# Carrying unfinished post-attention work of one block into the next in a fused attention and channel-mix kernel

## The chip, the cores and the metric

The kernel runs on the 8 cores of one Trainium2 chip. Each core computes two of the 16 sequences, with no exchange between cores. The metric is the device time of the slowest core in microseconds (us).

## What is computed

```python
# x: 16 sequences x 2048 positions x 1024 channels; layer 0
x = x + attn(layernorm(x))      # 16 heads of 64
x = x + ffn(layernorm(x))

# attn
q, k, v = split((x @ w_in.T + b_in).reshape(b, l, h, -1))
att = softmax(einsum('blhd,bmhd->blmh', q, k) / 8, axis=2)
opt = einsum('blmh,blhd->blhd', att, v)      # v at position l: only the row sums of att enter
out = opt @ w_out.T + b_out

# ffn
x_prev = x shifted by one position
xr = mu_r * x + (1 - mu_r) * x_prev
xk = mu_k * x + (1 - mu_k) * x_prev
out = sigmoid(xr @ W_r.T) * (square(relu(xk @ W_k.T)) @ W_v.T)
```

## The kernel before

Channels lie on partitions and positions along the free axis. One function, `walk`, runs once per engine and emits that engine's instructions in program order; waits on semaphores come out of counters that all five walks share. So the order of the calls in Python is the order of each engine's queue.

For each of the core's two sequences: x is loaded in bf16 into `qb`; a layer norm fills `ln`; then the q and k projections run (L348) with the attention tiles of block 0 between them. A **block** is 512 positions; there are four. A **tile** (`emit_tile`) is four matmuls of 64 rows (L438) into two of three PSUM buffers `sg`, and two exps of 128x1024 on ScalarE (L456), each of which also sums its rows. A block has 64 tiles: 4 groups of 128 positions, 8 head pairs, 2 halves of the keys.

The work behind a block's row sums is `gen_post(b)`, a generator that yields the cost of what it has just emitted, in units of one matmul of 128x512:
- alpha: VectorE waits for the exps emitted so far, then sums and normalizes (L486 to L492; yield 6), TensorE transposes (L504; yield 6);
- V: 8 groups of 8 matmuls (L533) and a broadcast matmul (L544), yield 9 each; Wo: 8 groups (L581), yield 8 each;
- the mark: `yield -1`;
- statistics (L614, L634; yield 16), layer norm, difference and mixing, nearly all VectorE (L642 to L731; yields of 1, seven of them);
- K: 8 groups (L749), yield 8 each;
- eight pairs R and F. R is 8 matmuls with W_r (L788), yield 8. F is 8 matmuls with W_v (L800), and with it are emitted the sigmoid on ScalarE (L812, L815, L817: exp, ln, exp), the product on VectorE (L825), the residual (L831) and the store; yield 8.

R and F use the two halves of one PSUM buffer `pacc` in turn; R of a pair takes the half that the product (L825) of the pair before has read. Weights come in quarters through three buffers of `wbuf`, loaded by POOL's queue (L155) as soon as the last reader of the buffer is known. R and F take a quarter each per two pairs.

The loop at the end of a sequence's code sets the order. `gen_attn(b)` emits one tile and yields 4. After each tile, `carry`, the post work of the block before, is advanced while its cost times 20 is below (tile cost - 8) times 27; both counts start at 0 in each block. Behind the block's last tile, what is left of `carry` is emitted at once, and `gen_post(b)` becomes the new `carry`. Block 0 has no tiles here, since they ran among the projections. After block 3 in the first sequence, `carry` is advanced up to the mark, and the rest follows after the layer norm of the second sequence. In the second sequence all of it is emitted at once.

Of the kernel before, what the change touches and what calls it, by code (L numbers as in the profile page):

```python
# [6 lines left out]

F32 = mybir.dt.float32
BF16 = mybir.dt.bfloat16
# [6 lines left out]
NBLK = 4  # L16
# [46 lines left out]
def build_program():  # L63
# [77 lines left out]
    def walk(en, engs):  # L141
# [74 lines left out]
        carry = None  # L216
# [10 lines left out]
        for s in range(NSEQ):  # L227
            sq = s * (8 + NBLK * 20)
# [4 lines left out]
                lambda g, s=s: g.dma_start(  # L233
                    bass.AP(qb, 0, [[16384, 128], [2048, 8], [1, 2048]]),
                    bass.AP(x_cm, s * C * T, [[2048, 128], [128 * 2048, 8], [1, 2048]])),
# [83 lines left out]
            if carry is not None:  # L319
# [4 lines left out]
                carry = None  # L324
# [148 lines left out]
            def gen_attn(b, kc_done):  # L473
                for lci in range(4):
                    lc = b * 4 + lci
                    for p in range(NCH):
                        for mh in range(2):
                            emit_tile(p, lc, mh)
                            yield 4

            def gen_post(b, qbase, si):
# [120 lines left out]
                        xr_issue(si, b, do + 2, (do + 2) % 2)  # L602
                    yield 8

                yield -1
                xbv = w.op("vector", lambda e: e.tensor_copy(
                    ar1[:, 0:4096], x1[:, :]), inc="v_dn")
                last_ar1_reader_v = xbv
# [238 lines left out]
            for b in range(NBLK):  # L847
                a_cost = 0
                b_cost = 0
                if b > 0:  # L850
                    ga = gen_attn(b, kc_done)
                    for c in ga:
                        a_cost += c
                        while carry is not None and b_cost * 20 < max(0, a_cost - 8) * 27:
                            try:
                                b_cost += next(carry)
                            except StopIteration:
                                carry = None
                if carry is not None:
                    for _ in carry:  # L860
                        pass
                if b == NBLK - 1:
                    att_last_t = w.cnt["t_mm"]
                carry = gen_post(b, sq + 8 + b * 20, s)
            if s == NSEQ - 1:
                for _ in carry:
                    pass
                carry = None
            else:
                for c in carry:  # L870
                    if c == -1:
                        break
                ln_free_t = w.cnt["t_mm"]
                ln_free_v = w.cnt["v_dn"]
# [5 lines left out]
    @block.tensor  # L880
    def _(e):
        walk("tensor", {"tensor": e})

    @block.vector
    def _(e):
        walk("vector", {"vector": e})

    @block.scalar
    def _(e):
        walk("scalar", {"scalar": e})  # L890
# [86 lines left out]
```

How the kernel before makes its waits and increments, by code:

```python
    def wait(self, engine, sem, val):  # L38
        if val is None or val <= 0:
            return
        if self.en == engine:
            key = sem
            if self.hw.get(key, 0) >= val:
                return
            self.hw[key] = val
            self.eng[engine].wait_ge(self.sems[sem], val)
# [3 lines left out]
    def op(self, engine, fn, inc=None, inc_amt=1, lag=0):  # L50
        own = self.OWN.get(engine)
        if own is not None:
            self.wait(engine, own, self.cnt[own] - lag)
        if self.en == engine:
            inst = fn(self.eng[engine])
            if inc is not None:
                inst.then_inc(self.sems[inc], inc_amt)
        if inc is not None:
            self.cnt[inc] += inc_amt
        return self.cnt[inc] if inc is not None else None
```

## Time and profile before

| what | us |
|---|---|
| timed runs, median (lowest, highest) | 2414.92 (2406.67, 2423.16), 2 runs |
| profiled execution | 2404.39 |
| its span, slowest core | 2402.8 (all cores 2392.5 to 2402.8) |
| mean granted TensorE clock, share of full speed | 0.796 to 0.804 |
| ScalarE, VectorE, TensorE matmul busy | 1249.6, 770.5, 1402.9 |

The profile is of one execution, taken on the slowest core. PE is TensorE's matmuls, PEld its weight loads, DVE VectorE, ACT ScalarE, POOL GpSimd, SP SyncE. A granted clock of 1.0 is 2.4 GHz, 0.5 is 1.2 GHz. "Idle before" names what ended an engine's idle time in front of an instruction.

### The profile page before, as it was taken

The page shows a single profiled execution, that of the slowest core. Times are in us where ns is not written, and L with a number is a line of the kernel's source. Part 1 is how long each engine was busy: PE and PEld are TensorE (multiplying, and loading weights), DVE is VectorE, ACT ScalarE, POOL GpSimd, SP SyncE. Part 2 cuts the span into 40 slices and gives each one's busy share as a digit, 9 for nine tenths or more (in the row PEclk, how much of TensorE's full clock was granted, in tenths as well). Part 3 has the DMA queues.
Part 4 walks back from the last instruction along what each step waited for, and adds up shares of the span by engine and source line. Part 5 has one row for each costly group of instructions (what it writes and reads, how often), then busy time and mean ns, then how long its engine had stood idle before and what let it go on. Part 6 is the DMA issues. An engine that isn't in the chain of part 4 may idle for free.

```text
span 2402.8 us, 22298 instructions; the slowest of 8 cores (2392.5 to 2402.8 us)
## 1 busy us (share of the span) xinstructions
PE 1402.9 (58%) x5984; PEld 454.6 (19%) x5984; DVE 770.5 (32%) x1500; ACT 1249.6 (52%) x2369; POOL 95.1 (4%) x182
## 2 busy tenths in 40 slices
PE   1467675646636673762236667765567376646635
PEld 0122221112212221221012222211122022212212
DVE  1711111351252236132771111114412622351362
ACT  0055557747847773810002655576588387747002
POOL 0000000000000000000000000000000000000000
PEclk9667776978968896887569777778789698878868
DMA  6011110423423441356015111113244144323514
GB/s 107 1 18 18 18 18 18 79 35 82 79 50 62 90 95 18 75 96 127 0 27 112 28 18 18 18 27 71 40 98 89 21 80 88 79 36 83 107 34 100
DMA packets 46873, 135.82 MB, mean 57 GB/s; under 512 B 5648, under 2 KB 5776, under 8 KB 46752
## 3 DMA queue, kind: packets, MB, share of 16 engines
q0 software_dynamic: 27424, 100.67, 25.1%
q1 hardware_dynamic: 19328, 33.72, 4.2%
q8 instruction: 53, 0.87, 0.1%
q14 instruction: 68, 0.56, 0.1%
HBM read 218.26 MB, written 16.78 MB: 98 GB/s over the span
## 4 chain that ended last, share of the span: by engine, by line
PE 45%; issue 18%; DVE 17%; DMA 10%; ACT 9%; DVEq 1%; ACTq 1%; POOL 0%; SPq 0%; POOLq 0%
PE sg L438 11%; PE pacc L348 10%; PE pacc L788 6%; PE pacc L533 6%; ACT e_scr L456 6%; PE pacc L749 5%; DMA xr_stage<-x_cm 5%; DMA qb<-x_cm 3%; DVE ar L716 2%; DVE ar L702 2%; DMA wbuf<-wpk 2%; PE pacc L800 1%; PE pacc L581 1%; ACT rt_scr L815 1%; PE pacc L614 1%
## 5 line engine op out<-in xcount | busy, mean ns | idle before, releaser
L456 ACT ACTIVATE e_scr<-sg 128x1024 bf16<-128x1024 f32 x1024 | 1034.9, 1019 | 421.2 <-PE sg L438 420.2
L438 PE MATMUL sg<-kb,qb 64*128 64x512 bf16 x2048 | 376.8, 450 | 436.9 <-ACT e_scr L456 436.9
L749 PE MATMUL pacc<-ar,wbuf 128*128 128x512 bf16 x512 | 133.8, 411 | 238.0 <-DVE prevc L731 238.0
L348 PE MATMUL pacc<-ln,wbuf 128*128 128x512 bf16 x1024 | 236.6, 396 | 8.6 <-DVE qb L391 6.9
L456 ACT ACTIVATION_READ_ACCUMULATOR e_scr<-sg 128x1 f32 x1024 | 205.5, 201 | 0.0
L438 PEld LDWEIGHTS sg<-kb,qb 64*128 64x128 bf16 x2048 | 68.8, 97 | 710.2 <-issue 710.2
L155 POOL DMA_DIRECT2D wbuf<-wpk x176 | 93.1, 531 | 2290.6 <-PE sg L438 1067.8
L788 PE MATMUL pacc<-ar,wbuf 128*128 128x512 bf16 x512 | 162.6, 475 | 31.6 <-DVE t_s L825 18.8
L533 PE MATMUL pacc<-ln,wbuf 128*128 128x512 bf16 x512 | 138.0, 418 | 39.4 <-DVE opt L561 37.5
L800 PE MATMUL pacc<-ar,wbuf 128*128 128x512 bf16 x512 | 128.0, 395 | 17.7 <-DMA wbuf<-wpk 17.3
L812 ACT ACTIVATE rt_scr<-pacc 128x512 f32<-128x512 f32 x64 | 38.2, 597 | 188.7 <-PE pacc L788 188.7
L581 PE MATMUL pacc<-opt,wbuf 128*128 128x512 bf16 x512 | 122.9, 388 | 15.5 <-DVE x L593 12.5
L348 PEld LDWEIGHTS pacc<-ln,wbuf 128*128 128x128 bf16 x1024 | 102.8, 101 | 144.5 <-issue 34.1
L391 DVE TENSOR_SCALAR qb<-pacc,bqkv_sb 128x512 bf16<-128x512 f32 x32 | 24.0, 751 | 303.4 <-PE pacc L348 303.4
L289 ACT ACTIVATE var_s<-var_s,eps_sb 128x512 f32<-128x512 f32 x8 | 5.8, 721 | 198.7 <-DVE var_s L286 198.7
L749 PEld LDWEIGHTS pacc<-ar,wbuf 128*128 128x128 bf16 x512 | 48.1, 103 | 322.4 <-issue 283.4
L553 DVE TENSOR_SCALAR v_scr<-pacc,bqkv_sb 128x512 bf16<-128x512 f32 x64 | 48.1, 751 | 179.8 <-PE pacc L533 179.8
L593 DVE SCALAR_TENSOR_TENSOR x<-pacc,bo_sb,xr_stage 128x512 f32<-128x512 f32 x64 | 47.6, 750 | 172.9 <-DMA xr_stage<-x_cm 94.4
L825 DVE TENSOR_TENSOR t_s<-pacc,rt_scr 128x512 f32<-128x512 f32 x32 | 22.1, 692 | 227.0 <-ACT rt_scr L817 179.7
L825 DVE TENSOR_TENSOR mean_s<-pacc,rt_scr 128x512 f32<-128x512 f32 x32 | 22.1, 692 | 202.3 <-ACT rt_scr L817 185.5
L788 PEld LDWEIGHTS pacc<-ar,wbuf 128*128 128x128 bf16 x512 | 53.0, 113 | 129.9 <-issue 101.6
L533 PEld LDWEIGHTS pacc<-ln,wbuf 128*128 128x128 bf16 x512 | 48.9, 104 | 125.4 <-issue 88.3
(77 smaller groups left out, 1062.8 us busy)
## 6 DMA issues: line engine op xcount, KB each, us to landing
wbuf<-wpk POOLq DMA_DIRECT2D x176, 512.0 KB, 5.9
xr_stage<-x_cm SPq DMA_DIRECT2D x64, 256.0 KB, 5.9
out_cm<-out_stage SPq DMA_DIRECT2D x64, 256.0 KB, 4.7
qb<-x_cm POOLq DMA_DIRECT2D x2, 4096.0 KB, 36.0
ident_sb<-ident_in SPq DMA_DIRECT2D x1, 64.0 KB, 3.1
ones_sb<-ones_in SPq DMA_DIRECT2D x1, 32.0 KB, 1.8
indic_sb<-indic_in SPq DMA_DIRECT2D x1, 32.0 KB, 6.1
bqkv_sb<-bqkv SPq DMA_DIRECT2D x1, 12.0 KB, 10.9
```

The costliest lines, as they stand in the source:

```text
L155: lambda g, slot=slot, src_q=src_q: g.dma_start(wbuf[:, slot * 2048:(slot + 1) * 2048], wpk[src_q, :, :]),
L348: lambda e, gq=gq, dcl=dcl, cc=cc, tt=tt, half=half: e.matmul(PA(half), wtile(gq, dcl, cc), ln[:, cc * 2048 + tt * 512: cc * 2048 + (tt + ...
L438: lambda e, p=p, lc=lc, mh=mh, n=n, r0=r0, g=g: e.matmul(sgs[g][:, n * 512:(n + 1) * 512], qb[r0:r0 + 64, p * 2048 + lc * 128: p * 2048 + ...
L456: lambda e, ab=ab, col=col, g=g, zt=zt: e.activation(e_scr[:, ab * 1024:(ab + 1) * 1024], sgs[g][:, :], AF.Exp, scale=float(SCALE), accum_ ...
L533: lambda e, gq=gq, dcl=dcl, cc=cc, b=b, pa=pa: e.matmul(PA(pa), wtile(gq, dcl, cc), ln[:, cc * 2048 + b * 512: cc * 2048 + (b + 1) * 512], ...
L553: lambda e, dv=dv, pa=pa, vsl=vsl: e.tensor_scalar(v_scr[:, vsl:vsl + 512], PA(pa), bqkv_sb[:, 16 + dv:17 + dv], 0.0, op0=OP.add, op1=OP.add),
L581: lambda e, gq=gq, dcl=dcl, dv=dv, pa=pa: e.matmul(PA(pa), wtile(gq, dcl, dv), opt[:, dv * 512:(dv + 1) * 512], start=(dv == 0), stop=(dv ...
L702: lambda e, c0=c0, dd0=dd0, cc=cc: e.scalar_tensor_tensor(bass.AP(ar1, 12288 + cc * 512 + 1, [[16384, 128], [1, 511]]), bass.AP(ar1, dd0 + ...
L716: lambda e, c0=c0, dd0=dd0, cc=cc: e.scalar_tensor_tensor(bass.AP(ar6, cc * 512 + 1, [[4096, 128], [1, 511]]), bass.AP(ar1, dd0 + 1, [[163 ...
L749: lambda e, gq=gq, dcl=dcl, cc=cc, pa=pa: e.matmul(PA(pa), wtile(gq, dcl, cc), ar6[:, cc * 512:(cc + 1) * 512], start=(cc == 0), stop=(cc ...
L788: lambda e, gqr=gqr, dcl=dcl, cc=cc, pfr=pfr: e.matmul(PA(pfr), wtile(gqr, dcl, cc), ar1[:, 12288 + cc * 512: 12288 + (cc + 1) * 512], sta ...
L800: lambda e, gqv=gqv, dcl=dcl, cc=cc, pff=pff: e.matmul(PA(pff), wtile(gqv, dcl, cc), ar1[:, 8192 + cc * 512: 8192 + (cc + 1) * 512], start ...
```

## The change

The remainder of `carry` is no longer emitted behind the last tile of a block. It is put in front of the next block's post work, and both are advanced as one. The mark now carries the block's number (-1 to -4), negative values are no longer added to the cost, and the first sequence's loop stops at the mark of block 3.

```diff
+from itertools import chain
...
-                yield -1
+                yield -1 - b
...
                         while carry is not None and b_cost * 20 < max(0, a_cost - 8) * 27:
                             try:
-                                b_cost += next(carry)
+                                v = next(carry)
+                                if v >= 0:
+                                    b_cost += v
                             except StopIteration:
                                 carry = None
-                if carry is not None:
-                    for _ in carry:
-                        pass
                 if b == NBLK - 1:
                     att_last_t = w.cnt["t_mm"]
-                carry = gen_post(b, sq + 8 + b * 20, s)
+                ng = gen_post(b, sq + 8 + b * 20, s)
+                carry = ng if carry is None else chain(carry, ng)
             if s == NSEQ - 1:
...
                 for c in carry:
-                    if c == -1:
+                    if c == -1 - (NBLK - 1):
                         break
```

## Rows read from the trace of the kernel before

**Rows 1.** The head of the page.

```profile
span 2402.8 us, 22298 instructions; the slowest of 8 cores (2392.5 to 2402.8 us)
```

**Rows 2.** Costliest groups: line, engine, tile; busy, mean ns; idle before and its releaser.

```profile
L456 ACT ACTIVATE e_scr<-sg 128x1024 bf16<-128x1024 f32 x1024 | 1034.9, 1019 | 421.2 <-PE sg L438 420.2
...
L749 PE MATMUL pacc<-ar,wbuf 128*128 128x512 bf16 x512 | 133.8, 411 | 238.0 <-DVE prevc L731 238.0
```

**Rows 3.** Table of stretches, columns in its first line, of block 2 and 1283.7 on.

```profile
core 3: us, PE busy (x) PEld busy (x) DVE busy (x) ACT busy (x) POOL busy (x), PEclk, DMA share, GB/s
612.70:680.00 67.30, 49.14 (x238) 15.72 (x236) 18.94 (x25) 52.31 (x101) 4.22 (x8) 0.96 0.47 90
681.00:725.00 44.00, 9.75 (x33) 2.50 (x34) 30.46 (x73) 10.27 (x20) 0.00 (x0) 0.58 0.02 5
...
753.50:809.90 56.40, 38.64 (x171) 11.81 (x170) 8.30 (x12) 47.50 (x91) 3.17 (x6) 0.88 0.35 71
813.30:820.40 7.10, 5.42 (x25) 2.18 (x24) 1.38 (x2) 3.15 (x6) 0.00 (x0) 1.00 0.48 126
1283.70:1313.00 29.30, 18.29 (x73) 6.92 (x71) 5.54 (x8) 8.95 (x15) 2.11 (x4) 0.93 0.52 108
```

**Rows 4.** Timeline (start, duration, engine, line), R/F pairs beside tiles in block 2.

```profile
781.09 0.61 PE L438 MATMUL sg<-kb,qb 64*128 64x512 bf16 x4 [2.95 <-ACT e_scr L456]
...
789.41 1.04 PE L438 MATMUL sg<-kb,qb 64*128 64x512 bf16 x4 [2.97 <-ACT e_scr L456]
...
800.08 3.36 PE L788 MATMUL pacc<-ar,wbuf 128*128 128x512 bf16 x8
...
803.37 0.61 PE L438 MATMUL sg<-kb,qb 64*128 64x512 bf16 x4
...
804.13 1.02 ACT L456 ACTIVATE e_scr<-sg 128x1024 bf16<-128x1024 f32 x1 [1.75 <-PE sg L438]
...
806.14 0.60 ACT L812 ACTIVATE rt_scr<-pacc 128x512 f32<-128x512 f32 x1
...
807.55 0.63 ACT L817 ACTIVATE rt_scr<-rt_scr 128x512 f32<-128x512 f32 x1
...
808.42 0.69 DVE L825 TENSOR_TENSOR mean_s<-pacc,rt_scr 128x512 f32<-128x512 f32 x1 [8.47 <-ACT rt_scr L817]
...
809.32 0.61 PE L438 MATMUL sg<-kb,qb 64*128 64x512 bf16 x4 [2.97 <-ACT e_scr L456]
```

**Rows 5.** Timeline, TensorE: last tile of block 1, first F drained, first tile of block 2.

```profile
591.15 0.78 PE L438 MATMUL sg<-kb,qb 64*128 64x512 bf16 x4 [2.97 <-ACT e_scr L456]
...
595.84 1.89 PE L800 MATMUL pacc<-ar,wbuf 128*128 128x512 bf16 x8 [0.61 <-DMA wbuf<-wpk]
...
602.39 0.61 PE L438 MATMUL sg<-kb,qb 64*128 64x512 bf16 x4
```

**Rows 6.** Timeline, VectorE and TensorE: alpha and the first two V groups of block 2.

```profile
609.40 0.23 DVE L486 TENSOR_TENSOR alpha_sb<-z_sb 128x64 f32<-128x64 f32 x1 [4.47 <-ACT e_scr L456]
...
612.70 3.18 PE L533 MATMUL pacc<-ln,wbuf 128*128 128x512 bf16 x8
...
617.74 1.89 PE L533 MATMUL pacc<-ln,wbuf 128*128 128x512 bf16 x8 [1.01 <-DVE opt L561]
```

**Rows 7.** Timeline, TensorE, block 3: the tile after R3, and the last F drained.

```profile
1001.40 0.60 PE L438 MATMUL sg<-kb,qb 64*128 64x512 bf16 x4
...
1036.10 1.89 PE L800 MATMUL pacc<-ar,wbuf 128*128 128x512 bf16 x8
```

**Rows 8.** Timeline, TensorE and POOL: F3, weight loads, F4 and F7 with no tiles beside.

```profile
1283.67 2.23 PE L800 MATMUL pacc<-ar,wbuf 128*128 128x512 bf16 x8
...
1286.44 1.05 POOL L155 DMA_DIRECT2D wbuf<-wpk  x2 [14.63 <-PE pacc L800]
...
1291.89 3.21 PE L800 MATMUL pacc<-ar,wbuf 128*128 128x512 bf16 x8 [2.76 <-DMA wbuf<-wpk]
...
1310.97 1.89 PE L800 MATMUL pacc<-ar,wbuf 128*128 128x512 bf16 x8
```

## Prediction

> **What bounds the kernel now.** I read the page's head and its costliest groups first [rows 1, 2]. No engine is full: ScalarE's exps are the largest piece, 1034.9 us busy, and still they sit 420 us behind TensorE. So nothing is bound as a whole, and the time must be read stage by stage. The table of stretches does that for block 2 of the first sequence [rows 3]. From 612.7 (first V group) to 680 the attention tiles run beside V and Wo; ScalarE is busy 52.3 of 67.3 us. From 681 to 725 VectorE computes layer norm and mixing and TensorE is busy 9.7 of 44 us: its first K matmul waits for that, 238.0 us over 8 blocks [rows 2]. From 753.5 to 809.9 come the R/F pairs (r matmuls, then Wfv matmuls) beside tiles: six cycles in 56.4 us, 9.4 each. From 813.3 to 820.4 the rest of the post work is drained alone, with ScalarE busy 3.15 of 7.1 us. This last stretch is what the change removes from the middle of a sequence.
>
> **The change part by part.** I write t0 to t63 for the 64 tiles of a block, and R0, F0 to R7, F7 for the pairs of one post block. Counting the yields by the loop's own rule gives the order exactly.
>
> Before, every block with tiles ends with R6 after t63 and then drains F6, R7, F7: 24 matmuls of 128x512. Three times per sequence.
>
> After, block 1 still ends with R6 at t63. Block 2 takes F6, R7, F7 at t2, t3, t4, has its alpha step at t6 and V0 at t8, and ends with F4 at t63. Block 3 takes R5 to F7 between t2 and t9, alpha at t10, V0 at t13, and ends with R3 at t63. What is left, F3 to F7, is 72 matmuls in one drain. The same 72 as before, and no instruction, byte or buffer is added. So the first-order gain is nothing: the work outside the tiles stays, it is only gathered. What decides is how each order packs.
>
> The unit prices. Two exps of a tile take 2.0 us (1019 ns each) [rows 2]. A sigmoid is three ScalarE operations, 806.14 to 808.18, 2.05 us [rows 4]. ScalarE takes them in order, and they are issued with F, so behind the exps of the tile that F follows. The next R needs the PSUM half that VectorE empties after the sigmoid: 0.24 us wait, 0.69 us on VectorE and about 0.25 us to R, so 1.2 us after the sigmoid's end. R is 1.9 us at 2.4 GHz and 3.36 us where the granted clock has fallen to 1.2 GHz [rows 4]. The next tile's matmuls reach ScalarE 0.75 us after they start (803.37 to 804.13).
>
> Now the order. Before, the R/F pairs run [t R][t F][t]: a tile's exps stand between the sigmoid and the tile with R, so ScalarE has two tiles (4 us) of work while R waits and runs. That cycle is 8.3 us with a fast R (781.09 to 789.41) and 9.9 with a slow one (the tile before R at 800.08 to the tile at 809.32); the mean of 9.4 says that some 0.65 of them were slow [rows 3, 4]. After, the budget starts block 2 with 24 units of old work, and the count falls so that all pairs of block 2 run [t R][t][t F]: the sigmoid ends directly before the tile with R. ScalarE then has only that tile, 2.0 us, while sigmoid to R (1.2), R (1.83) and the next tile (0.75) take 3.8 us: a stall of 1.8 us, or 3.7 with a slow R and slow tile. With 0.65 of the pairs slow that is 3.0; I take 3.1, since TensorE idles more. A cycle is then 6.0 + 2.05 + 3.1 = 11.15 us.
>
> Per sequence:
> - Start of block 2. Before, t63's matmuls to V0 took 612.70 - 591.15 = 21.55 us [rows 5, 6]. After: 2.9 us to the end of t63's exps (0.9 to reach ScalarE, 2.0), seven tiles (t0 to t6) 14.0, two sigmoids 4.1, one stall 3.1, end of the exps that alpha waits for to V0 3.5 (alpha starts at 609.40, V0 at 612.70): 27.6. That is +6.1, with four tiles more done.
> - V0 to R0 of block 2: 41 tiles in both. Five tiles instead of four fall into VectorE's long stretch, where ScalarE is idle anyway; the tile saved elsewhere is worth about 2 us: -2.0. At nothing, if that tile was hidden.
> - R0 to the end of block 2. Before, 753.5 to 820.43, the drain included: 66.9 [rows 3, 5]. After: four cycles of 11.15 = 44.6, and R4 to the end of t63's exps 7.9: 52.5. That is -14.4.
> - Start of block 3. Before, t0 to V0, 602.39 to 612.70 in the like place: 10.3. After: eleven tiles 22.0, sigmoids 4 to 7 8.2, stalls 3.1 + 3.1 + 1.0, alpha to V0 3.5: 40.9. That is +30.6, with nine tiles more done.
> - V0 to R3 of block 3: 50 tiles and four tiles in VectorE's stretch in both: 0.
> - End. Before, from the tile after R3 (1001.40) to the end of the last F (1036.10 + 1.89): 36.6 [rows 7]. After, F3 to F7 alone. The rows of the post block that runs with no tiles show exactly these: 1283.67 to 1312.86, 29.2 us [rows 8]. -7.4.
>
> The sum is 6.1 - 2.0 - 14.4 + 30.6 - 7.4 = +12.9 us per sequence, +25.8 for two. The profiled execution took 2404.4 us (span 2402.8), so 2430. The two timed runs before were 2406.7 and 2423.2, median 2414.9; the profiled one agrees with the lower.
>
> Bounds. With every R fast (stall 1.8) the sum is about +1.6 per sequence, with every R slow and the hidden tile worth nothing about +20: 2407 to 2445.
>
> The end drain has a price that the small drains barely pay. Only three weight buffers exist, so the next Wfv quarter is requested when F3 ends and F4 starts at 1291.89, 5.45 us after the request at 1286.44 and 8.2 us after F3 started; it waits 2.76 us for the load [rows 8]. In the first small drain the same wait was 0.61 us, as two tiles lay between [rows 5]. The Trainium skill, "DMA: Bandwidth & Descriptors", section "Anatomy of one DMA — SWDGE (gpsimd) path", fits a load as 2.0 us plus bytes over 436 GB/s, an estimate of 3.2 us for 512 KB; by it F4 and F6 would wait 0.5 us each, and the total would be about 9 us less. The trace's 5.45 us disagrees and decides.
>
> **The rivals.**
> (1) The order of the pairs costs nothing: the stall is swallowed by TensorE's slack, and a cycle stays 9.4. For it: TensorE is busy only 38.6 of 56.4 us there [rows 3]. Against it: the stall is ScalarE's, and it waits 1.75 us for tiles even now [rows 4]. Seven stalls at 1.75 less are 12 us per sequence: 2406.
> (2) The middle drains really vanish: 6.6 us (595.84 to 602.39) and 7.1 us, ScalarE half idle in the second [rows 3, 5], and what falls out at the end costs matmuls only, 48 x 1.9 / 8 = 11.4 us, with the 2 us of the hidden tile. That is -4.3 per sequence: 2396. Against it: in the like long stretch TensorE is busy only 18.3 of 29.3 us [rows 3], and the displaced R/F work slows the tiles beside it. The Trainium skill, "Perfetto Trace Analysis", section "Optimization Strategy", says that regimes bound by different engines gain from being interleaved; read on the middle drains alone it predicts this case. The work that is taken out of the tiles at the end stands against it.
> (3) Slower by over 2%: TensorE's clock does not come back after the joint. V0 is slow (3.18 us) behind the bare tiles and V1 fast (1.89) [rows 6]; the drain may be what wakes it, with clock 1.00 [rows 3]. If V, Wo and K ran at 1.2 GHz in blocks 2 and 3, 24 groups x 1.3 us x 4 = 125 us: 2555. It passes 2% from about 26 of the 96 groups on. Against it: the stretch from 612.7 to 680 holds 0.96 although it begins slow.
>
> **How the numbers follow.** The forecast, with its bounds 2407 to 2445, has 0.64; (1) 0.20; (2) 0.11; (3) 0.05. The predicted time is 2430. The range takes in (1) and most of (2): 2394 to 2450. Over 2% faster or slower, about what a measurement of this kernel can tell from no change, means under 2367 or over 2463. Of (2) I leave 0.02 for a gain beyond its sum; (3) is the only slow case. Faster 0.02, same 0.93, slower 0.05.
>
> **What would show it.** Right: no TensorE stretch without tiles between blocks 1 and 2 and between 2 and 3; one drain of about 29 us after block 3's tiles, with two waits of near 2.8 us for weights; R-to-R cycles near 11 us in block 2 and near 9.4 in blocks 1 and 3; V0 of block 2 about 27 us after t63. Wrong: cycles of 9.4 in block 2 (rival 1), a granted clock of 0.5 through V and Wo (rival 3), or fewer waits in the end drain.

## The result and the profile after

The changed kernel takes 2448.56 us (median of 11 runs, 2435.01 to 2531.06), the kernel before 2410.93 (10 runs, 2402.82 to 2495.6). The ratio is 1.014, 95% interval 1.0107 to 1.0173: slower, by about 34 us, and within 2%. Where a few runs of either kernel lie far above the rest, the ratio leaves them out. The forecast was +25.8 us, a ratio of 1.011.

The head of the changed kernel's page, and its groups that answer to [rows 1, 2] and to the R and F matmuls. All lines are one higher than before.

```profile
span 2439.6 us, 22310 instructions; the slowest of 8 cores (2422.0 to 2439.6 us)
...
L457 ACT ACTIVATE e_scr<-sg 128x1024 bf16<-128x1024 f32 x1024 | 1036.1, 1021 | 443.2 <-PE sg L439 442.2
...
L750 PE MATMUL pacc<-ar,wbuf 128*128 128x512 bf16 x512 | 139.2, 424 | 231.0 <-DVE prevc L732 230.9
...
L789 PE MATMUL pacc<-ar,wbuf 128*128 128x512 bf16 x512 | 158.5, 465 | 81.5 <-ACT e_scr L457 41.9
```

The F group from the list of groups of the same kernel, with all releasers:

```profile
L801 PE MATMUL pacc<-ar,wbuf 128*128 128x512 bf16 x512 | 138.0, 418 | 29.0 <-DMA wbuf<-wpk 29.0
```

And the R and F groups on the page of the kernel before:

```profile
L788 PE MATMUL pacc<-ar,wbuf 128*128 128x512 bf16 x512 | 162.6, 475 | 31.6 <-DVE t_s L825 18.8
...
L800 PE MATMUL pacc<-ar,wbuf 128*128 128x512 bf16 x512 | 128.0, 395 | 17.7 <-DMA wbuf<-wpk 17.3
```

The work is the same: the page of either kernel counts 5984 matmuls, 1500 instructions on VectorE, 2369 on ScalarE and 182 on GpSimd. What grew is idle time: TensorE ahead of R from 31.6 to 81.5 us, ahead of F for weights from 17.3 to 29.0, and ScalarE ahead of exps from 421.2 to 443.2. The wait ahead of K, which is VectorE's long stretch, is no longer than before (238.0 to 231.0).

The table of stretches of the changed kernel: V to statistics in block 2, four R/F cycles in block 2, a piece at the start of block 3, and the long drain.

```profile
core 6: us, PE busy (x) PEld busy (x) DVE busy (x) ACT busy (x) POOL busy (x), PEclk, DMA share, GB/s
619.90:686.00 66.10, 48.06 (x237) 15.32 (x236) 18.88 (x25) 54.13 (x104) 4.23 (x8) 0.96 0.51 95
760.10:802.50 42.40, 25.70 (x112) 7.76 (x113) 4.99 (x8) 31.85 (x62) 2.11 (x4) 0.87 0.29 57
823.00:830.00 7.00, 4.06 (x12) 1.09 (x12) 1.39 (x2) 3.52 (x7) 0.23 (x1) 0.76 0.70 108
1023.70:1051.70 28.00, 16.65 (x73) 6.52 (x71) 5.54 (x8) 8.80 (x15) 2.11 (x4) 1.00 0.55 112
```

Against [rows 3]: V and Wo of block 2 are unchanged at a granted clock of 0.96. In block 3 they have 0.98 before and after, and K went from 0.95 to 0.90 in block 2 and from 0.90 to 0.85 in block 3. That is far from 0.5, so rival (3) is out. The R/F cycles take 42.4 / 4 = 10.6 us at a granted clock of 0.87, where before they took 9.4 at 0.88. It is not the clock that makes them longer. The long drain takes 28.0 us on this core, TensorE busy in 16.65 of them.

One cycle of block 2 in the changed kernel, on TensorE, ScalarE and VectorE:

```profile
792.69 1.89 PE L789 MATMUL pacc<-ar,wbuf 128*128 128x512 bf16 x8 [3.01 <-ACT e_scr L457]
794.51 0.61 PE L439 MATMUL sg<-kb,qb 64*128 64x512 bf16 x4
795.26 1.02 ACT L457 ACTIVATE e_scr<-sg 128x1024 bf16<-128x1024 f32 x1 [1.75 <-PE sg L439]
...
796.52 0.61 PE L439 MATMUL sg<-kb,qb 64*128 64x512 bf16 x4 [1.41 <-ACT e_scr L457]
797.06 1.90 PE L801 MATMUL pacc<-ar,wbuf 128*128 128x512 bf16 x8
...
799.27 0.61 ACT L813 ACTIVATE rt_scr<-pacc 128x512 f32<-128x512 f32 x1
...
801.56 0.69 DVE L826 TENSOR_TENSOR mean_s<-pacc,rt_scr 128x512 f32<-128x512 f32 x1 [8.33 <-ACT rt_scr L818]
...
802.50 1.44 PE L789 MATMUL pacc<-ar,wbuf 128*128 128x512 bf16 x3 [3.00 <-ACT e_scr L457]
```

R has ended at 794.6, but its sigmoid starts only at 799.27, behind the exps of two tiles. The product follows at 801.56, ends at 802.25, and the next R starts at 802.50. The line names the exps as what R waited for; by the times it is the product on VectorE. While R waits and runs, ScalarE has one tile's exps to do and then idles; the row at 795.26 shows this for the R at 792.69, 1.75 us. The Trainium skill, "TensorE: Matmul & The Clock Gate", section "Architectural detail: the array is 16× 32×32, not 1× 128×128", calls ScalarE's queue strictly first in, first out, and this agrees.

The long drain after block 3's tiles, TensorE and POOL:

```profile
1023.70 1.89 PE L801 MATMUL pacc<-ar,wbuf 128*128 128x512 bf16 x8
1026.13 1.06 POOL L156 DMA_DIRECT2D wbuf<-wpk  x2 [18.22 <-PE pacc L801]
1027.29 1.89 PE L789 MATMUL pacc<-ar,wbuf 128*128 128x512 bf16 x8 [1.70 <-DVE mean_s L826]
1032.21 1.89 PE L801 MATMUL pacc<-ar,wbuf 128*128 128x512 bf16 x8 [3.03 <-DMA wbuf<-wpk]
...
1045.09 1.89 PE L801 MATMUL pacc<-ar,wbuf 128*128 128x512 bf16 x8 [2.73 <-DMA wbuf<-wpk]
```

There are two waits for weights here, 3.03 and 2.73 us, as in [rows 8]. This core's drain is a short one. Over the six cores of the table below, F3 to F7 take 30.6 us in sequence 1 (28.0 to 36.8) and 32.5 in sequence 2 (28.7 to 35.6), and the waits for weights in them lie between 2.2 and 4.9 us.

To set the steps of the sum against both traces, I took the starts of the V0 and R0 groups of every post block and averaged them over cores 0, 1, 3, 5, 6 and 7. In the traces of cores 2 and 4 some matmul records are missing. Within one step the six cores spread by 1 to 8 us.

| from, to | before, seq. 1 / 2 | after | difference | forecast |
|---|---|---|---|---|
| V0 to R0, block 1 | 140.0 / 138.2 | 141.2 / 140.7 | +1.2 / +2.5 | 0 |
| R0 of block 1 to V0 of block 2 | 77.8 / 76.3 | 85.7 / 84.4 | +7.9 / +8.0 | +6.1 |
| V0 to R0, block 2 | 139.2 / 138.9 | 138.8 / 137.8 | -0.4 / -1.1 | -2.0 |
| R0 of block 2 to V0 of block 3 | 76.9 / 76.9 | 93.7 / 95.0 | +16.8 / +18.1 | +16.2 |
| V0 to R0, block 3 | 138.5 / 138.3 | 138.2 / 135.2 | -0.3 / -3.0 | 0 |
| R0 of block 3 to V0 of the last post block | 71.9 / 71.8 | 65.7 / 67.9 | -6.2 / -3.9 | -7.4 |
| sum | 644.3 / 640.5 | 663.3 / 661.0 | +19.0 / +20.6 | +12.9 |

These steps add up to +39.5 us. The rest of the kernel took 6.4 us less in the changed kernel's profiled execution: 1.4 before the first V0, 0.9 between the sequences, 4.2 behind the last V0. What made this rest shorter is not shown.

### The profile page after: what moved, and what is told of

It is laid out like the page before. It is cut to its first block, busy times and chain, and to the rows that moved or that the text cites. A ratio compares the mean times of both kernels' runs of the same rounds, so it can differ in the third digit from the quotient of the medians.

```text
span 2439.6 us, 22310 instructions; the slowest of 8 cores (2422.0 to 2439.6 us)
## 1 busy us (share of the span) xinstructions
PE 1411.3 (58%) x5984; PEld 455.8 (19%) x5984; DVE 770.0 (32%) x1500; ACT 1251.7 (51%) x2369; POOL 95.2 (4%) x182
## 4 chain that ended last, share of the span: by engine, by line
PE 45%; issue 19%; DVE 17%; ACT 9%; DMA 9%; DVEq 1%; ACTq 1%; POOL 0%; SPq 0%; POOLq 0%
PE sg L439 11%; PE pacc L349 9%; ACT e_scr L457 6%; PE pacc L789 6%; PE pacc L750 6%; PE pacc L534 5%; DMA xr_stage<-x_cm 4%; DMA qb<-x_cm 3%; PE pacc L582 2%; DMA wbuf<-wpk 2%; PE pacc L801 2%; DVE ar L717 2%; DVE ar L703 2%; ACT rt_scr L816 1%; PE pacc L615 1%
## 5 line engine op out<-in xcount | busy, mean ns | idle before, releaser
L457 ACT ACTIVATE e_scr<-sg 128x1024 bf16<-128x1024 f32 x1024 | 1036.1, 1021 | 443.2 <-PE sg L439 442.2
L439 PE MATMUL sg<-kb,qb 64*128 64x512 bf16 x2048 | 381.8, 455 | 417.0 <-ACT e_scr L457 417.0
L750 PE MATMUL pacc<-ar,wbuf 128*128 128x512 bf16 x512 | 139.2, 424 | 231.0 <-DVE prevc L732 230.9
L349 PE MATMUL pacc<-ln,wbuf 128*128 128x512 bf16 x1024 | 235.7, 394 | 8.8 <-DVE qb L392 6.8
L789 PE MATMUL pacc<-ar,wbuf 128*128 128x512 bf16 x512 | 158.5, 465 | 81.5 <-ACT e_scr L457 41.9
L801 PE MATMUL pacc<-ar,wbuf 128*128 128x512 bf16 x512 | 138.0, 418 | 29.0 <-DMA wbuf<-wpk 29.0
L534 PE MATMUL pacc<-ln,wbuf 128*128 128x512 bf16 x512 | 132.7, 406 | 38.0 <-DVE opt L562 36.2
L349 PEld LDWEIGHTS pacc<-ln,wbuf 128*128 128x128 bf16 x1024 | 102.6, 101 | 143.9 <-issue 33.2
L750 PEld LDWEIGHTS pacc<-ar,wbuf 128*128 128x128 bf16 x512 | 49.4, 105 | 319.2 <-issue 282.5
L789 PEld LDWEIGHTS pacc<-ar,wbuf 128*128 128x128 bf16 x512 | 52.6, 112 | 180.6 <-issue 151.2
L801 PEld LDWEIGHTS pacc<-ar,wbuf 128*128 128x128 bf16 x512 | 50.1, 105 | 115.5 <-issue 75.7
```

The costliest lines, as they stand in the source:

```text
L349: lambda e, gq=gq, dcl=dcl, cc=cc, tt=tt, half=half: e.matmul(PA(half), wtile(gq, dcl, cc), ln[:, cc * 2048 + tt * 512: cc * 2048 + (tt + ...
L439: lambda e, p=p, lc=lc, mh=mh, n=n, r0=r0, g=g: e.matmul(sgs[g][:, n * 512:(n + 1) * 512], qb[r0:r0 + 64, p * 2048 + lc * 128: p * 2048 + ...
L457: lambda e, ab=ab, col=col, g=g, zt=zt: e.activation(e_scr[:, ab * 1024:(ab + 1) * 1024], sgs[g][:, :], AF.Exp, scale=float(SCALE), accum_ ...
L534: lambda e, gq=gq, dcl=dcl, cc=cc, b=b, pa=pa: e.matmul(PA(pa), wtile(gq, dcl, cc), ln[:, cc * 2048 + b * 512: cc * 2048 + (b + 1) * 512], ...
L750: lambda e, gq=gq, dcl=dcl, cc=cc, pa=pa: e.matmul(PA(pa), wtile(gq, dcl, cc), ar6[:, cc * 512:(cc + 1) * 512], start=(cc == 0), stop=(cc ...
L789: lambda e, gqr=gqr, dcl=dcl, cc=cc, pfr=pfr: e.matmul(PA(pfr), wtile(gqr, dcl, cc), ar1[:, 12288 + cc * 512: 12288 + (cc + 1) * 512], sta ...
```

## The experiments

Two theories. STALL: the 34 us come from the order in which R and F fall among the tiles. GATHER: they come from carrying work over and draining it at the end. All ratios below are to the kernel before on the same chip. A ratio's distance from 1, times 2405 us, gives the microseconds. Figures for steps and cycles are means or medians over the six cores of a trace that have all matmul records.

**The order alone, in both directions.** In the changed kernel the order of block 2 is set back, in the kernel before the other order is set in all blocks:

```diff
 # changed kernel (a1_phase)
-                b_cost = 0
+                b_cost = 2 if b == 2 else 0
 # kernel before (b2_phase)
-                b_cost = 0
+                b_cost = 2 if b > 0 else 0
```

> The changed kernel, but the cost count of block 2 starts at 2. The order of the R/F pairs in block 2 becomes [t R][t F][t], as in the kernel before; blocks 1 and 3, the carried work and the end drain stay. Theory STALL (the order of a pair among the tiles sets its price, 10.8 us a cycle in block 2 instead of 9.1): the cycle in block 2 falls back to about 9.1, some 7 us per sequence come back, so about 14 us of the 34, ratio to the kernel before near 1.008. Rival GATHER (what costs is that R/F work is carried into the next block and drained at the end, the order among the tiles is free): cycle and time as in the changed kernel, ratio 1.014.

Measured: ratio 1.0068 (1.0037 to 1.0098). Some 17 of the 34 us are back; by the two intervals, 6 to 28. The steps of the table agree: their sums fell from 663.3 and 661.0 us to 653.4 and 652.5. The edit also moves what is carried at the start of block 2 by a tile: the step from R0 of block 1 got 2.4 and 2.8 us longer, that from R0 of block 2 9.8 and 9.7 shorter.

> The kernel before, but the cost count of blocks 1 to 3 starts at 2. Nothing is carried over, the three drains of F6, R7, F7 stay, only the order within the blocks becomes [t R][t][t F]. STALL: six blocks with six cycles at 1.7 us more, +60 us, 2465, ratio about 1.025, with nothing of the change in it. GATHER: 2406, ratio 1.00.

Measured: 2467.77 us, ratio 1.0223 (1.0177 to 1.0268), +54 us, with nothing carried anywhere. STALL stands. A cycle of b2_phase, TensorE, with ScalarE's idle time in it:

```profile
999.97 1.89 PE L788 MATMUL pacc<-ar,wbuf 128*128 128x512 bf16 x8 [3.01 <-ACT e_scr L456]
...
1004.35 1.90 PE L800 MATMUL pacc<-ar,wbuf 128*128 128x512 bf16 x8
...
1009.79 1.89 PE L788 MATMUL pacc<-ar,wbuf 128*128 128x512 bf16 x8 [3.01 <-ACT e_scr L456]
```

```profile
1002.54 1.02 ACT L456 ACTIVATE e_scr<-sg 128x1024 bf16<-128x1024 f32 x1 [1.74 <-PE sg L438]
```

It is the cycle of the changed kernel's block 2: 9.82 us, ScalarE idle for 1.74. The next table has the medians of all cycles within a block (six per block, four in block 2 of the changed kernel), sorted by whether R was fast (near 1.9 us, as where the granted clock is 1.0, 2.4 GHz) or slow (over 2.6 us, most of it at 1.2 GHz):

| order | R fast | R slow | share slow |
|---|---|---|---|
| [t R][t F][t], before | 8.32 | 9.96 | 0.63 |
| [t R][t][t F], b2_phase | 9.81 | 11.45 | 0.35 |
| [t R][t][t F], block 2 after | 9.82 | 11.45 | 0.42 |

The order costs 1.5 us a cycle at either clock. In the mean a cycle grew by less, from 9.35 to 10.47 us in b2_phase, since fewer of its R were slow. The edit of b2_phase also moves K groups by one tile. Of the time that its blocks added, 42 us lie between R0 and the next V0 and 14 between V0 and R0, so not all of the 54 us belongs to the R/F order.

**The mark.** In the changed kernel the mark of -1 is no longer counted, which moves block 1 by one unit. K7 falls one tile later, and two tiles instead of one lie between R0 and F0; R0 stays behind the same tile. c1_mark counts it again:

```diff
 # on a1_phase (c1_mark)
-                                if v >= 0:
-                                    b_cost += v
+                                b_cost += max(v, -1)
```

> a1_phase (the changed kernel with the order of block 2 set back), and the mark again lowers the cost count by 1, as in the kernel before. Block 1 then is emitted exactly as before, and all pairs that run inside their own block have the order [t R][t F][t]. Theory PARTS (the 34 us are a sum: order in block 2 some 14, the uncounted mark in block 1 some 4, the carried pairs and the end drain the rest): another 3 to 5 us back, 2420 to 2425, ratio about 1.005. Rival: the mark moves nothing that counts, and a1_phase's 1.007 stays.

Measured: ratio 1.0047 (1.0025 to 1.0069), 5 us less than a1_phase. The two intervals overlap, so the time alone doesn't show it. The traces show where the order acts: the first cycle of block 1 falls from 9.75 us on each of six cores in a1_phase to 8.32 on each of six in c1_mark, and V0 to R0 of block 1 from 141.2 to 139.4 us (140.8 to 138.6 in sequence 2).

**The weights.** Four buffers instead of three, in the kernel before, in the changed kernel and in c1_mark:

```diff
-    wbuf = A(nc.sbuf_tensor("wbuf", [128, 6144], BF16))
+    wbuf = A(nc.sbuf_tensor("wbuf", [128, 8192], BF16))
-            slot = i % 3
+            slot = i % 4
-            if qpos == i + 3 and qpos < NQS:
-                load_quarter(i + 3)
+            if qpos == i + 4 and qpos < NQS:
+                load_quarter(i + 4)
```

> The kernel before with four weight buffers instead of three (a scratch tile is cut by its unused third to make room); each quarter is requested one quarter earlier. The waits for weights go: three of 2.8 us in each sequence's post block without tiles, 0.6 in small drains; -16 to -20 us, near 2390. It is here to be compared with the next.

Measured: 2391.7 us, ratio 0.9918 (0.9894 to 0.9941), -20 us.

> The changed kernel with four weight buffers. Theory WEIGHTS (the waits for weights in its long end drain are a good part of its price): two more waits of 2.8 us per sequence go than in the kernel before with four buffers, so it falls from 34 us behind to about 23 behind that one: 2413. Rival: what the waits cover (the sigmoid and the product ahead of the next R) is nearly as long, and the distance stays 30 us or more: 2420 to 2425.

Measured: ratio 0.9992 (0.9967 to 1.0018). It is 18 us behind the kernel before with four buffers, not 34: the waits, with what they push back, were some 16 us. The intervals alone don't tell this from the 11 expected. The traces place it: F3 to F7 in the long drain take 23.3 and 24.0 us, where they took 30.6 and 32.5 with three buffers, 15.8 us less over both sequences.

> c1_mark (carried work and the long end drain of the changed kernel, every pair that runs in its own block in the order of the kernel before) with four weight buffers, to be set against the kernel before with four buffers, 0.992 of before. Theory PARTS: what c1_mark still lost, 5.6 us per sequence, is the two waits for weights of 2.8 us in the end drain, so with four buffers carrying costs nothing: 2388 to 2396, within 3 us of the kernel before with four buffers. Rival: the joint has a price of its own (carried pairs at the start of blocks 2 and 3): 8 to 12 us behind it, about 2400.

Measured: 2391.99 us, ratio 0.9921 (0.9899 to 0.9943), the same as 0.9918; the two intervals leave room for 8 us either way. With the order as before and no wait for weights, carrying the work costs nothing that the times show, and brings nothing. From the V0 of block 1 to that of the last post block it takes 646.0 and 644.6 us, against 643.3 and 641.8 in c2_before_four. The long drain in it, TensorE:

```profile
1015.63 1.89 PE L789 MATMUL pacc<-ar,wbuf 128*128 128x512 bf16 x8 [1.59 <-DVE mean_s L826]
1017.36 1.89 PE L801 MATMUL pacc<-ar,wbuf 128*128 128x512 bf16 x8
1020.89 1.89 PE L789 MATMUL pacc<-ar,wbuf 128*128 128x512 bf16 x8 [1.65 <-DVE t_s L826]
```

F follows R directly, and a pair takes 5.26 us.

**The sigmoid, issued with R.** On ScalarE the three operations move from F's step to R's, ahead of R's yield, in the kernel before and in the changed one:

```diff
+                    w.wait("scalar", "t_mm", mmr)
+                    w.wait("scalar", "v_dn", rt_free_v)
+                    rpsum_free_sc = w.op("scalar", ...)   # exp, then ln, exp
                     yield 8
                     w.wait("tensor", f"g_w{sv}", slot_loads[sv])
```

> The kernel before, with the sigmoid issued on ScalarE directly behind the matmuls of R, ahead of the exps of the next tile, instead of with F. STALL: VectorE frees the PSUM half for the next R long before its tile comes, no R waits for it, a cycle beside tiles takes three tiles and a sigmoid, 8.1 to 8.5 us instead of 9.1; seven cycles in six blocks, -25 to -40 us, 2365 to 2380. GATHER says nothing of it; the rival here is that ScalarE now waits for the slow R (3.4 us) itself and loses what it wins: 2406.

Measured: 2381.07 us, ratio 0.9864 (0.9828 to 0.99), -33 us. Over the six cycles of a block, one takes 8.49 us in the mean, where it took 9.35 before. R is slow in 0.33 of them, where it was in 0.63. 36 cycles at 0.86 us are 31 us, so the gain lies where it was expected.

> The changed kernel with the same early sigmoid. STALL: the order among the tiles no longer matters, cycles of block 1, 2 and 3 are alike (8.1 to 8.5 us), and the changed kernel comes to within 5 to 15 us of the kernel before with the early sigmoid: 2375 to 2390. GATHER: it stays 34 us behind it.

Missed. Its timed runs lie between 2414.98 and 2480.14 with a median of 2437.11 and give no interval; its profiled execution spans 2421.4 us against 2377.4 for b1_early. Such a gap is what GATHER forecast, and no longer the 5 to 15 us of STALL. The first three cycles of block 2 did not become like those of block 3: they take 9.8 and 10.0 us in the two sequences, those of block 3 8.5. TensorE in block 2:

```profile
774.39 1.89 PE L789 MATMUL pacc<-ar,wbuf 128*128 128x512 bf16 x8 [0.17 <-DVE mean_s L826]
776.21 0.61 PE L439 MATMUL sg<-kb,qb 64*128 64x512 bf16 x4
779.67 0.61 PE L439 MATMUL sg<-kb,qb 64*128 64x512 bf16 x4 [2.86 <-ACT e_scr L457]
781.33 3.29 PE L811 MATMUL pacc<-ar,wbuf 128*128 128x512 bf16 x8 [1.05 <-DMA wbuf<-wpk]
784.55 0.61 PE L439 MATMUL sg<-kb,qb 64*128 64x512 bf16 x4
785.63 1.89 PE L789 MATMUL pacc<-ar,wbuf 128*128 128x512 bf16 x8 [0.48 <-DVE t_s L826]
```

R no longer waits long (0.17 and 0.48 us), so the sigmoid's place was one part. The other is F. In this order F stands behind two tiles, and the second tile must wait 2.86 us for ScalarE to free a buffer. Then F comes late and right behind this idle time: it runs slow in 0.7 to 0.8 of these pairs, and the next R comes one tile behind it. The F shown takes 3.29 us, with a granted clock of 0.55 from 781.33 to 784.5; it also waits 1.05 us for weights, which few of the others do. So the order [t R][t F][t] was the faster one with the sigmoid in either place. That its gain comes from F standing one tile behind R, close behind the same wait, is a reading of these rows. No run has the early sigmoid with carried work and the old order, so how much of the distance to b1_early is the order's stays open.

**Nothing left to drain.** The kernel before with the early sigmoid, paced so that F7 falls on the last tile:

```diff
-                        while carry is not None and b_cost * 20 < max(0, a_cost - 8) * 27:
+                        while carry is not None and b_cost * 20 < max(0, a_cost - 8) * 29:
```

> The kernel before with the early sigmoid and the post work paced at 29 instead of 27, so that F7 falls on the last tile and nothing is left to drain or to carry. The three drains of a sequence (7 to 8 us each, 44 us in all) go under the tiles, where two fewer tiles lie between the pairs. If ScalarE has room there (a cycle of 8.0 us beside 3 tiles has none, one beside 2.67 tiles 0.7 less but the order alternates): between 20 and 30 us better than b1_early, 2350 to 2360. If the mixed order (R, gap, F in a third of the pairs) eats it: 2370 to 2380, no better than b1_early.

Missed by more than either case: 2426.86 us, ratio 1.0047 (1.0028 to 1.0065), 44 us worse than b1_early. Per block, V0 to R0 got 3.4 to 6.1 us shorter (R0 behind t42 instead of t45), and R0 to the next V0 went from 71.6 to 83.3 us (block 1). From R0 to R7 a cycle takes 9.0 us in the mean, where it takes 8.5 beside three tiles in b1_early. One group of c4_early_ratio in which two tiles stand between R and F:

```profile
596.73 0.60 PE L438 MATMUL sg<-kb,qb 64*128 64x512 bf16 x4
600.19 1.04 PE L438 MATMUL sg<-kb,qb 64*128 64x512 bf16 x4 [2.85 <-ACT e_scr L456]
601.16 2.98 PE L810 MATMUL pacc<-ar,wbuf 128*128 128x512 bf16 x8
```

It is the late, slow F of a3_early again. The expectation had this order in a third of the pairs, but by the cost count it is half of them (2, 3, 6 and 7), and there 0.97 of the F groups ran slow. How much of the 44 us is the order and how much the tiles moved into the pairs, this run doesn't part.

**Both gains, and the tiles where nothing runs.**

> The kernel before with the early sigmoid and four weight buffers together. Both gains lie in different places (33 us in the pairs beside tiles, 19 us in the waits for weights where there are no tiles), so they add: 2355 to 2362, ratio about 0.978. If they overlap, 2375.

Measured: 2359.47 us, ratio 0.9784 (0.9752 to 0.9815), -52 us; 33 and 20 add up.

c4_early_ratio moved tiles to the pairs and lost, so d3_stretch moves them the other way: into the stretch where VectorE works alone, at the price of a longer drain.

```diff
 # on d1_early_four: the six places of this form
-                yield 1
+                yield 8
```

The six lines emit all seven steps, since one of them stands in a loop and is reached twice; no step keeps its cost of 1.

> d1_early_four, with the six VectorE steps of layer norm and mixing counted at 8 units each instead of 1 (the seventh and the rest unchanged). 13 tiles instead of 4 are then emitted before the first K group, where TensorE and ScalarE idle for 30 us a block; in return the pairs F3 to F7 are drained without tiles, three times per sequence, as the changed kernel does it once. A pair without tiles and without waits for weights takes 5.24 us, one beside three tiles 8.2, so a tile moved is worth 1.0 us: nine tiles in six blocks, -54 us, 2305 to 2315. If the exps hold up VectorE or K (the layer norm's two ScalarE operations come behind the tiles), or the end drain costs more than 5.24 a pair: -20 us or less.

Measured: 2301.86 us (2296.14 to 2304.31), ratio 0.9543 (0.9517 to 0.9568), -110 us, -58 against d1_early_four. The page of d3_stretch:

```profile
span 2294.6 us, 22351 instructions; the slowest of 8 cores (2282.0 to 2294.6 us)
...
L456 ACT ACTIVATE e_scr<-sg 128x1024 bf16<-128x1024 f32 x1024 | 1036.2, 1021 | 257.6 <-PE sg L438 257.2
...
L749 PE MATMUL pacc<-ar,wbuf 128*128 128x512 bf16 x512 | 135.6, 416 | 100.6 <-DVE prevc L731 100.5
```

Against d1_early_four, ScalarE's idle time ahead of exps fell from 377 to 258 us, and TensorE's ahead of K from 238 to 101, since more than half of the latter is now spent on tiles. The step from V0 to R0 holds nine more tiles and grew by 2.0 us or less; R0 to the next V0 got 9.9 to 11.1 us shorter. This kernel drains F3 to F7 in every block with tiles, as the changed kernel does in block 3. With four buffers such a drain takes 23.2 to 23.7 us. It is the fastest kernel of the study. The Trainium skill, "Perfetto Trace Analysis", section "Optimization Strategy", says that interleaving stretches with different most-contended engines may improve performance. d3_stretch agrees, -58 us for tiles beside VectorE's work. c4_early_ratio also interleaves more, now where ScalarE and TensorE already share the time, and lost 44 us, a part of it to the order of R and F.

## Why the prediction was right, point by point

**No first-order gain: right.** d2_c1_four against c2_before_four, 0.9921 and 0.9918, shows that carrying and gathering the same 72 matmuls is worth nothing by itself.

**The order of the pairs: right in mechanism, the term a little large.** The forecast named the stall in the middle of block 2, 1.8 us with a fast R. The trace has 1.75. With a fast R the cycle was put at 9.9 us and took 9.82; with a slow one it was put at 11.75 and took 11.45. The mean was put at 11.15 and is 10.68, since R was slow in 0.42 of the pairs and not in 0.65. The counterpart was read well: 9.4 us before, with 0.65 of the R slow, is 9.35 with 0.63 over six cores. a1_phase and b2_phase show that the term is the order's: 17 us back in one and most of 54 us lost in the other.

**The start of block 3: too small.** From R0 to the end of t63's exps, block 2 took 50.8 us in both sequences (up to the start of t63, with the forecast's own 2.9 us added) for 52.5 forecast. From there to V0 of block 3 it took 43.0 and 44.3 us for 40.9. The two errors offset each other in part, so that +16.8 and +18.1 stand beside +16.2.

**What was missed: block 1.** "After, block 1 still ends with R6 at t63" is true, but the forecast took the whole block for unchanged. The uncounted mark shifts K7 and F0, and from V0 of block 1 to V0 of block 2 the loss was 9.1 and 10.6 us where 6.1 were forecast. c1_mark shows part of it, about 5 us over both sequences. The start of block 2 itself (t63's matmuls to V0) was well met: it went from 21.55 to 28.1 us on the profiled cores, for 27.6 forecast.

**The end drain: right in kind, too small in price.** The drain was put at 29.2 us, and on the profiled core it took 28.0. Over six cores it took 30.6 and 32.5. The 36.6 us of the part before that it replaces were 36.3 and 36.1. So the step from R0 of block 3 gained 6.2 and 3.9 us for 7.4. c3_after_four shows the price of the waits and of what they push back: 15.8 us over both sequences. The sum held most of it inside the 29.2, but did not name it.

**The load time.** By the fit that the prediction takes from the Trainium skill, "DMA: Bandwidth & Descriptors", section "Anatomy of one DMA — SWDGE (gpsimd) path", it estimated waits of 0.5 us each. They were 3.03 and 2.73, and the measurement stands. The rows show two loads requested together (x2), where the estimate took one, so they do not test the fit itself.

**The bounds.** The lower one, +1.6 us per sequence, does not follow from the terms: seven or eight stalls of 1.8 instead of 3.1 us take 9.1 to 10.4 from 12.9 and leave +2.5 to +3.8. With every R fast, the cycle of 9.4 before would be 8.3 as well, which that bound leaves out.

**Where luck helped.** The steps of the sum took +39.5 us for +25.8. That the whole came out at 34 is in part due to the 6.4 us less in stretches that the forecast held at no change. The two profiled executions are 36.8 us apart (2404.39 and 2441.16).

**The rivals.** (1), the order is free: refuted by b2_phase, 54 us slower with nothing carried. (2), the middle drains vanish: refuted; they are gone, and TensorE and ScalarE idle more elsewhere. (3), the clock: refuted; V and Wo kept their granted clock of 0.96 and 0.98 in blocks 2 and 3, and K had 0.90 and 0.85.

The parts, by the runs: the order in block 2 some 17 us, the mark some 5, and what is left (11 us, c1_mark) is gone with four buffers. Each of these differences can be off by some 8 to 11 us by its intervals. Four buffers alone take 16 us of the distance away, more than the 11, so the parts do not add up to the microsecond.

## What to carry to other kernels

When work is interleaved by a cost count, write out the order that the count gives, block by block: here two units of offset changed how the matmul groups fall among the tiles, which cost 1.5 us in each R/F cycle and 54 us in all. Try dependent groups close together behind one wait, and issue the step that frees the buffer (here the sigmoid) as soon as its input is there. Before removing a drain, look at what a unit of work costs in each place: here nine tiles cost next to nothing where VectorE worked alone, and a drain without tiles was cheap once its weights were there.

## What the runs showed of the hardware

A group of 8 matmuls was often slow where an idle time of TensorE of near 3 us stood just ahead of it, but not each time. Behind 3.0 us of idle time R took 1.89 us at 792.69 in the changed kernel, at a granted clock of 1.00, and 3.18 us at 604.42, at a mean of 0.58. I sorted the R and F groups of blocks 1 to 3 by whether over 2.5 us of idle time stood within 1.6 us ahead of them. Of those, 161 of 212 were slow in the kernel before, 168 of 173 in c4_early_ratio, but only 78 of 184 in b2_phase. Of all others in the kernel before, 8 of 364 were slow, but 99 of 575 in b1_early. Which group is hit follows the order: in the kernel before it is R, in block 2 of a3_early it is F.

Two weight quarters, requested together, arrived late enough that the wait ended 6.1 us after the request (1026.13 to 1032.21) in the changed kernel, and 5.45 us after it in [rows 8].
